# First pass of a graph network: per-node weight tables and a mask in place of gathered rows, with count blocks made inside the pass

## The edit

`node_products` is a new stage: for every node it multiplies the 16 features into the second-layer weights, which gives a table of 49 x 20 numbers per node in HBM (49 MB). In the new `send_count_pass` each tile of 128 edges loads the table rows of 8 nodes that follow its first `dst`, 49 partitions of 160 numbers, by an address read from a list in SBUF. TensorE multiplies with these 160 columns, and a mask of 8 columns per edge selects its node in VectorE's product. The gather of feature rows is gone. Edges are assigned to tiles in order, so that a tile's `dst` span is short. One count block a group is made in the pass, 625 of 800, and `count_subs` makes the other 175 ahead of it; `place_blocks` writes the keys of all blocks to HBM first. The counts are laid out by sub-chunks of 5 blocks, and `block_sums` reads them in that layout.

```diff
+WY = 8
+SUB = 5
+RECORD = 3 * SUB * TA
+HIDDEN = NGB // SUB - 35
...
+def node_products(nc, d, k):
+    nout, nodes, half, pairs = NV + NS, 250, N // 2, 4
...
+        chunks, lots = half // nodes, nout // 2
...
+                for n in range(chunks * lots):
+                    ch, lot, bank = n // lots, n % lots, n % pairs * 2
...
+                    for side in range(2):
+                        for jj in range(2):
+                            rows = at(side, jj)
+                            mm = nc.tensor.matmul(ps[LOW * side:LOW * side + LOW, bank + jj, 0:nodes], w2y[rows, 2 * lot + jj, :],
+                                                  xT[rows, ch * nodes:(ch + 1) * nodes], start=True, stop=True)
...
+def send_count_pass(nc, d, k):
...
+                def step(s, j, half, odd):
+                    g, slot, turn = group(s, j)
+                    if j == 0:
...
+                        sp.dma_start(keys[:, odd, :], d["block_keys"][:, bass.ds(s, 1), :].rearrange("p o n -> p (o n)")).then_inc(keys_in[odd], 16)
...
+                    at_least(sp, h_made, g - R + 1)
+                    sp.sem_inc(refills, 1)
+                    sp.dma_start(ea[0:FE, slot, :], d["ea_t"][one].rearrange("o f e -> (o f) e")[:, 0:UP * P]).then_inc(loaded[slot], 16)
+                    sp.dma_start(ea[LOW:LOW + FE, slot, 0:GE - UP * P], d["ea_t"][one].rearrange("o f e -> (o f) e")[:, UP * P:GE]
+                                 ).then_inc(loaded[slot], 16)
+                    for t in range(T):
+                        first = sp.value_load(k["tile_i"][0:1, bass.ds(g * T + t, 1)], min_val=0, max_val=N - WY)
+                        if t == 0:
+                            at_least(sp, w_made, (g - R + 1) * T)
+                            sp.sem_inc(prod_refills, 1)
+                        sp.dma_start(prods[LOW * (t % 2):LOW * (t % 2) + FE + 1, slot, t // 2, :],
+                                     d["products"][:, bass.ds(first, WY), :].rearrange("f n j -> f (n j)")).then_inc(prods_in[slot], 16)
+                    at_least(sp, msg_ready, g - R + 1)
+                    sp.sem_inc(unit_refills, 1)
+                    sp.dma_start(unit[:, slot, :, :], d["units"][one].rearrange("o p c -> (o p) c")).then_inc(unit_in[slot], 16)
+                    if j == R - 1 and (not isinstance(s, int) or s >= 2):
+                        store(s - 2, odd)
...
+                def weights(s, j, odd):
...
+                        nc.tensor.matmul(joined[:, (odd + j) % 2 * 2 + t % 2, t // 2 * wide:(t // 2 + 1) * wide],
+                                         hT[own, slot, t // 2 * P:(t // 2 + 1) * P], prods[own, slot, t // 2, :],
+                                         start=True, stop=True).then_inc(w_made, 1)
+                def count(b, half_slot):
...
+                    pe.wait_ge(pair_ready, b + 1)
+                    at_least(pe, evicted, b)
+                    for t in range(TA):
+                        for half in range(2):
+                            mm = nc.tensor.matmul(block_ps[:, half, :], hot_p[:, half_slot, t, 0:QA],
+                                                  hot_k[:, half_slot, t, half * HALF:(half + 1) * HALF], start=(t == 0), stop=(t == TA - 1))
...
+                def step(s, j, half, odd):
+                    weights(s, j, odd)
+                    rank(s, j, 1)
+                    front(s, j, 2)
+                    count(s * R + j - 1, (odd + j + 1) % 2)
...
+                def step(s, j, half, odd):
...
+                        nc.vector.tensor_tensor(prod[:, lot, :, :],
+                                                joined[:, parity * 2 + 1 - n, 0:tiles * wide].rearrange("p (t w o) -> p t o w", t=tiles, w=WY),
+                                                hot_w[:, parity, lot, :].unsqueeze(2).to_broadcast([P, tiles, nout, WY]), ALU.mult).then_inc(w_used, 1)
...
+                    multiply(0)
+                    multiply(1)
+                    locate(s, j, 1, (0,))
+                    mask(s, j, 1, 1 - parity)
+                    add_up(0)
+                    locate(s, j, 1, (1,))
+                    add_up(1)
+                    pair_parts(s, j, half, odd)
+                    pair_keys(s, j, odd, 0)
...
+                    locate(s, j, 1, (2, 3))
+                    pair_keys(s, j, odd, 1)
+                    pair_keys(s, j, odd, 2)
+                    pair_keys(s, j, odd, 3).then_inc(pair_ready, 1)
...
-        count_blocks(nc, d, k)
+        place_blocks(nc, d, k)
+        count_subs(nc, d, k, "blocks", HIDDEN, NGB // SUB - HIDDEN, True)
...
-                    send_pass(nc, d, k, 0)
+                    node_products(nc, d, k)
+                    send_count_pass(nc, d, k)
```

More of the change, by code:

```diff
@@ L158, in prepare @@
         low = c.sb("low", [NP, R])
+        tilef = c.sb("tilef", [NP, R, T])
+        tilei = c.sb("tilei", [NP, R, T], I32)
+        high_t = c.sb("high_t", [NP, R, T])
+        low_t = c.sb("low_t", [NP, R, T])
+        bad_t = c.sb("bad_t", [NP, 1])
         over = c.sb("over", [NP, R])
@@ L226, in _ @@
                 link(nc.vector.tensor_copy(basei[:, :], basef[:, :]))
+                dst_t = dst_nat[:, :].rearrange("q (j p t) -> q j t p", j=R, t=T)
+                link(nc.vector.tensor_scalar(tilef[:, :, :], dst_t[:, :, :, 0], float(N - WY), None, ALU.min))
+                link(nc.vector.tensor_copy(tilei[:, :, :], tilef[:, :, :]))
                 v.sem_inc(bases, 1)
@@ L233, in _ @@
                 link(nc.vector.tensor_tensor(over[:, :], over[:, :], low[:, :], ALU.add))
-                nc.vector.tensor_reduce(bad[:, :], over[:, :], AX.X, ALU.add).then_inc(bad_ready, 1)
+                nc.vector.tensor_reduce(high_t[:, :, :], dst_t, AX.X, ALU.max)
+                link(nc.vector.tensor_reduce(low_t[:, :, :], dst_t, AX.X, ALU.min))
+                link(nc.vector.tensor_tensor(high_t[:, :, :], high_t[:, :, :], tilef[:, :, :], ALU.subtract))
+                link(nc.vector.tensor_tensor(low_t[:, :, :], low_t[:, :, :], tilef[:, :, :], ALU.is_lt))
+                link(nc.vector.tensor_scalar(high_t[:, :, :], high_t[:, :, :], float(WY - 1), None, ALU.is_gt))
+                link(nc.vector.tensor_tensor(high_t[:, :, :], high_t[:, :, :], low_t[:, :, :], ALU.add))
+                link(nc.vector.tensor_reduce(bad_t[:, :], high_t[:, :, :].rearrange("q j t -> q (j t)"), AX.X, ALU.add))
+                link(nc.vector.tensor_reduce(bad[:, :], over[:, :], AX.X, ALU.add))
+                nc.vector.tensor_tensor(bad[:, :], bad[:, :], bad_t[:, :], ALU.add).then_inc(bad_ready, 1)
                 v.wait_ge(ev_in, 16)
@@ L639, in place_edges @@
         above = c.sb("above", [P, P])
-        src_in, counted, dve, x_loaded, x_split, x_stored = (
-            c.sem(y) for y in ("src_in", "counted", "dve", "x_loaded", "x_split", "x_stored"))
+        dst = c.sb("dst", [P, NG * T], I32)
+        first = c.sb("first", [P, NG * T])
+        src_in, dst_in, tiles_in, counted, dve, x_loaded, x_split, x_stored = (
+            c.sem(y) for y in ("src_in", "dst_in", "tiles_in", "counted", "dve", "x_loaded", "x_split", "x_stored"))
         with nc.Block() as block:
@@ L645, in _ @@
                 sp.dma_start(src[:, :], d["src_pos"]).then_inc(src_in, 16)
+                sp.dma_start(dst[:, :], d["dst_pos"]).then_inc(dst_in, 16)
+                sp.dma_start(first[:, :], d["tile_f"].partition_broadcast(P).rearrange("q o g -> q (o g)")).then_inc(dst_in, 16)
+                sp.dma_start(k["tile_i"][:, :], d["tile_i"]).then_inc(tiles_in, 16)
+                sp.wait_ge(tiles_in, 16)
                 sp.dma_start(x_in[:, :, :].rearrange("p a f -> p (a f)"), d["x"].rearrange("(p a) f -> p (a f)", p=NP)).then_inc(x_loaded, 16)
@@ L684, in _ @@
                 link(nc.vector.tensor_scalar(key[:, :], key[:, :], -1.0, None, ALU.mult))
+                v.wait_ge(dst_in, 32)
+                link(nc.vector.tensor_tensor(k["rel"][:, :], dst[:, :], first[:, :], ALU.subtract))
                 v.wait_ge(counted, 4)
@@ L1047, in _, with over_rounds @@
                     link(nc.vector.tensor_scalar(k["flag4"][:, :], most[:, :], float(MID), None, ALU.is_gt))
+def over_rounds(eng, step):
+    for s in range(3):
+        for j in range(R):
+            step(s, j, s // 2, s % 2)
+    with eng.Fori(1, ROUNDS // 2 - 1) as q:
+        for odd in (1, 0):
+            for j in range(R):
+                step(q * 2 + (2 - odd), j, q + (1 - odd), odd)
+    for s in range(ROUNDS - 2, ROUNDS):
+        for j in range(R):
+            step(s, j, s // 2, s % 2)
@@ new lines, in node_products, with at, move, _ @@
+def node_products(nc, d, k):
+    nout, nodes, half, pairs = NV + NS, 250, N // 2, 4
+    with Scope(nc, "products") as c:
+        xT = c.sb("xT", [P, half])
+        w2y = c.sb("w2y", [P, nout, LOW])
+        stage = c.sb("stage", [P, 2, nodes, nout])
+        ps = c.banks(8)[0]
+        loaded, made, moved_v, moved_a = (c.sem(x) for x in ("loaded", "made", "moved_v", "moved_a"))
```

(207 more changed lines are left out.)

259 lines of the change are left out of this document (253 added, 6 removed).

## What the kernel has to compute

```python
def _edge_weights(edge_attr, w1, b1, w2, b2):
    return jax.nn.relu(edge_attr @ w1 + b1) @ w2 + b2     # 48 -> 48 -> 320

w = _edge_weights(edge_attr, fc0_w1, fc0_b1, fc0_w2, fc0_b2)
wa = w[:, :NS * NS].reshape(E, NS, NS)                    # NS, NV = 16, 4
wb = w[:, NS * NS:].reshape(E, NS, NV)
x = node_attr[dst]
msg_s = jnp.einsum('ei,eij->ej', x, wa) * inv
msg_v = jnp.einsum('ei,eij,ec->ejc', x, wb, sh1) * inv    # sh1: unit vector of the edge
out = _seg_mean(jnp.concatenate([msg_s, msg_v.reshape(E, NV * 3)], axis=-1), src, N)
...
# later, three times: agg = segment_sum(norm[:, None] * h[row], col)   # row = src, col = dst
```

## Baseline

| quantity | value |
|---|---|
| median time of three runs | 14090.99 us (14089.79 to 14094.15) |
| profiled execution, own time | 14072.42 us |
| profiled execution, span | 14070.7 us |
| busy: PE, DVE, ACT, POOL | 10970.6, 9893.7, 4238.2, 6126.7 us |
| HBM read, written | 1029.49 MB, 366.26 MB |
| 2600 to 6100 us, nearly all first pass: busy PE, DVE, ACT, POOL | 2994.76, 3119.19, 2018.59, 2614.79 us of 3500 |
| same stretch: mean granted clock, traffic | 0.59, 49 GB/s |
| 950 to 2450 us, mostly count stage: busy PE, DVE | 1268.76, 1414.94 us of 1500 |

### Profiler output for the unedited kernel

How to read it: one execution, slowest core, us unless ns; L and a number is a source line. 1 busy time by engine, 2 the same in 40 slices (tenths; PEclk the granted TensorE clock), 3 DMA queues, 4 the chain that set the end, 5 groups by cost and what they waited for, 6 DMA issues and landing times. The chain is left out here.

```text
span 14070.7 us, 248347 instructions
## 1 busy us (share of the span) xinstructions
PE 10970.6 (78%) x55318; PEld 6014.3 (43%) x55318; DVE 9893.7 (70%) x19805; ACT 4238.2 (30%) x11457; POOL 6126.7 (44%) x6305
## 2 busy tenths in 40 slices
PE   2999968888888888844888888888883455999755
PEld 1333325555555555543444444444443333444533
DVE  6999989888888888888777777777778623111322
ACT  1444436555555555500222222222220000000000
POOL 1000007777777777710777777777771000000000
PEclk9999986555565555566655555555555676999677
DMA  4422222222222222222111111111113474555274
GB/s 188 199 109 127 109 106 50 49 49 49 49 49 49 49 49 49 49 94 88 47 43 44 44 43 44 44 43 44 44 43 117 182 296 168 191 195 192 95 295 203
DMA packets 1036222, 1398.00 MB, mean 99 GB/s; under 512 B 523535, under 2 KB 943731, under 8 KB 980965
## 3 DMA queue, kind: packets, MB, share of 16 engines
q1 hardware_dynamic: 825548, 1262.12, 26.2%
q0 software_dynamic: 210560, 134.55, 3.5%
HBM read 1029.49 MB, written 366.26 MB: 99 GB/s over the span
## 5 line engine op out<-in xcount | busy, mean ns | idle before, releaser
L778 POOL DMA_INDIRECT table<-send_msg,send_idx x6250 | 5988.4, 958 | 1953.0 <-issue 1594.1
L814 PE MATMUL send_joined<-fc_w,send_hT 49*128 49x320 f32 x12500 | 4083.0, 718 | 2.7 <-issue 0.7
L1010 DVE TENSOR_REDUCE send_msg<-send_prod 128x40 f32<-128x640 f32 (+1 forms) x2500 | 2449.9, 980 | 1091.9 <-DMA table<-send_msg,send_idx 1091.9
L1001 DVE TENSOR_TENSOR send_prod<-send_joined,send_xrow 128x640 f32<-128x640 f32 x2500 | 2471.9, 989 | 252.9 <-PE send_joined L814 183.7
L814 PEld LDWEIGHTS send_joined<-fc_w,send_hT 49*128 49x128 f32 x12500 | 2161.1, 306 | 950.5 <-issue 833.3
L793 PE MATMUL send_bank<-send_ea,fc_w 128*128 128x384 f32 x2500 | 1853.3, 841 | 169.6 <-DMA send_win<-x_terms 98.8
L1496 DVE TENSOR_TENSOR aggT<-aggT,dense_bank 128x20 f32 x2400 | 422.3, 176 | 2093.7 <-DVE aggT L1496 1574.9
L1399 PE MATMUL blocks_joined<-blocks_hot_k,blocks_hot_p 125*125 125x500 bf16 x6400 | 1590.4, 391 | 227.9 <-DVE blocks_hot_k L1383 125.3
L1480 PE MATMUL dense_bank<-dense_ring,terms 125*64 125x500 fp8e4 x9600 | 1193.6, 407 | 547.6 <-DVE aggT L1496 517.1
L861 ACT ACTIVATE send_hT<-send_bank,fc_b 128x384 f32<-128x384 f32 x1250 | 721.2, 577 | 2781.4 <-PE send_bank L793 2780.9
L1383 DVE TENSOR_SCALAR blocks_hot_k<-blocks_iota_k,blocks_key_now,blocks_weight_now 125x1000 bf16<-125x1000 f16 x3200 | 1518.7, 543 | 0.0
(11 more groups left out here) (266 smaller groups left out, 9382.0 us busy)
## 6 DMA issues: line engine op xcount, KB each, us to landing
dense_ring<-counts SPq DMA_DIRECT2D x384, 1562.5 KB
counts<-blocks_stage SPq DMA_DIRECT2D x32, 6250.0 KB
bucket_planes<-table SPq DMA_DIRECT2D x200, 560.0 KB
table<-send_msg,send_idx POOLq DMA_INDIRECT x6250
send_ea<-in_ea_t SPq DMA_DIRECT2D x1250, 72.0 KB
send_dst_q<-in_dst_rows SPq DMA_DIRECT2D x1250, 64.0 KB
send_ea<-in_ea_t SPq DMA_DIRECT2D x1250, 48.0 KB
table<-blocks_zeros POOLq DMA_DIRECT2D x20, 2800.0 KB
```

What stands on the lines that cost most here:

```text
L778: pool.indirect_dma_start(rows, bass.IndirectOffsetOnAxis(ap=idx[:, slot, t:t + 1], axis=0), msg[:, slot, t, at:msgw], None).then_inc(land ...
L814: nc.tensor.matmul(w_ps[:, t, 0:nin * nout], hT[own, slot, t // 2 * P:(t // 2 + 1) * P], w2[own, :], start=True, stop=True).then_inc(w_mad ...
L1001: nc.vector.tensor_tensor(prod[:, lot, :, :], w_ps[:, lot, 0:nin * nout].rearrange("p t (o i) -> p t o i", i=nin), xrow[:, slot, lot, 0:ni ...
L1010: nc.vector.tensor_reduce(msg[:, slot, LOTS[n], 0:nout], prod[:, LOTS[n], :, :], AX.X, ALU.add).then_inc(sums, 1)
```

## Timing with the edit

Slower: a run takes 7.7% more time than it did.

The kernel became slower: 15171.14 us (median of 4 runs, 15164.79 to 15173.63) against 14091.74 us, a ratio of 1.0765 with a 95% interval of 1.0747 to 1.0784. The profiled execution has a span of 15163.1 us, 1092 us more than the one before.

The account below looks back on a forecast made before the run. SyncE's queue was expected to bind the first pass at 8.6 us a group; 14,091 - 1,445 (count stage) + 1,430 (pass) + 470 (tables, key records, zeroing) = 14,546 us. It predicted 14,540 us, range 13,600 to 15,050 us.

Parts of the forecast that it names:

- Which queue would bind: First pass: SyncE's queue binds, with a register read and table load per tile, at 8.6 us a group against 6.3.
- The cost of the five table loads: SyncE in the first pass: five reads, gaps and issues of 0.33 us come to about 6.6 us a group.
- The 0.8 us given to a read: SyncE in the first pass: estimated register read, out of 1.17 us between the end of one issue and the next.
- the rest of SyncE's group: First pass: other loads, waits and a fifth of a store add 2 us, making 8.6 us a group.
- the sum of 14,546 us: Whole kernel: 14,091 - 1,445 + 1,430 + 470 us.
- The count stage: Ahead of the pass: moving 625 blocks out, at 2.31 us of VectorE busy time each, removes about 1,445 us.
- The table stage, key records and zeroing: Outside the pass: 350 us for 1,000 matmuls and 49 MB of stores, about 120 us for key records and zeroing.
- The way to the other side: First pass: cheap register reads let VectorE pace it at 7.0 us a group; kernel about 13,580 us; chance of faster 0.31.
- TensorE, also put near 7 us: First pass: TensorE loses half its weight columns, gains eight matmuls, and lands near 7 us a group.

## Review

### Why the prediction was right in direction and wrong in size

The main cause of the slowdown is SyncE's queue in the first pass. It reads a row from SBUF and issues a load for every tile, five times a group of 640 edges, and with 9.58 us of work a group (the pass took 6.31 us a group before) it has become the slowest of all engines; the next slowest, GpSimd with its scatters, needs about 6.5 us. SyncE stood 938 us waiting for free slots in this pass before the change and not at all after it; its one wait there, 24.6 us, is for the last count blocks. With the five reads alone left out the kernel took 13195.13 us in place of 15171.14, the pass fell to 6.45 us a group, and the waits for free slots were back (750.6 us).

*Which queue would bind.* That SyncE would limit the pass was said and is shown by the run without the reads. The cost of the five table loads was put at 6.6 us a group, and they take 6.6 us, 1.33 us each. The 0.8 us given to a read was an estimate without a row behind it: the read alone takes 0.43 us, and only with its address, check and spaces is it 0.77 us. The issue takes 0.31 us.

*The step that failed* is the rest of SyncE's group, put at 2 us, "the other loads, waits and a fifth of a store". It measured 9.58 - 6.6 = 3.0 us. A plain group, without store or jump, costs 8.4 to 8.5 us, so the other loads take 1.8 to 1.9 us and use up the estimate alone. About 1.1 us a group is beyond that, and of it the sum had only the share of a store. Over one turn of the loop, ten groups, the records show four parts: the jump back, 0.43 us a group (4.26 us a jump; before, a turn had five groups and its jump took 0.23 us); the store and the load of keys, 0.3 us; longer issues and one longer read just behind a store, 0.17 us; and four stops of 0.36 to 0.40 us inside the longer loop body, 0.13 us. Count blocks are part of it: with all of them made ahead, SyncE's pass takes 8.86 us a group, and with its loop body halved on top of that 8.61 us. A group of 9.58 us in place of 8.6 us makes (0.98 x 625) about 610 us, nearly all of the 625 us by which the sum of 14,546 us was short; the other misses below nearly cancel.

*The count stage* was to give back 1,445 us and gave 1,293. The time per block had been summed from the busy times of two groups of instructions that overlap, 2.31 us, where 1730 us over 800 blocks make 2.16; and the 175 blocks that stay take 437 us, 2.5 us each.

*The table stage, key records and zeroing* were put at 470 us; the stretch that holds the tables grew by 290 us. The 707 ns taken there for a matmul is the mean of one record, and each of these matmuls leaves two; the 1,000 matmuls of the table stage stand as 2,000 records, 214 us of TensorE's time in all. *The stages behind the pass* were left out of the sum and took 66 us more. With +2,044 us for the pass (1,430 was forecast), the sum is -1,293 - 14 + 290 + 2,044 + 66 = 1,093 us, against 455 us forecast, and the time came out above the range.

*The way to the other side* was said to be that reads are cheap, with 13,580 us (its own terms add up to about 13,550). With the reads left out the kernel took 13195.13 us: faster than the kernel before by 883 us. The pass was then not paced by VectorE at 7.0 us, as the forecast had it, but by GpSimd's scatters at 6.47 us, with VectorE busy for 5.85 us a group (3655 us over 625) and TensorE, also put near 7 us, for 4.9 (3055 us). The halved products and the count blocks in idle time are therefore a gain on the compute engines, which the queue that feeds them more than takes back. That kernel loads other rows than the result needs, so its time shows what the other engines allow and not what a complete kernel has been shown to reach.

*A rival that the trace suggests* is the counts' store: ScalarE waits 2246 us for it in the changed kernel. With all count blocks made ahead the pass was still 8.86 us a group, and with the reads left out and the store kept the wait was gone. It is an effect of the late issue.

### What to carry to other kernels

A queue that only issues transfers has a budget of its own, and busy times do not show it: count its instructions per step, here 0.5 us for a transfer whose address comes from the loop counter and 1.3 us for one whose address is read from memory, before trading compute for more and smaller loads. Whether it has become the limit is seen from its waits: here the queue that had waited 938 us for free slots waited for none, and with the reads left out it waited 750.6 us again. To settle it, leave the suspected instructions out and see whether the waits come back. A long wait of another engine for a store or a load says nothing against the transfer itself until one has looked at when it was issued.

### What the runs showed of the hardware that was not expected

A jump back in a loop can be dear, and the length of the body alone does not tell how dear. On SyncE in the first pass, from the branch to the next instruction (medians):

| kernel | instructions in the body | jump, us |
|---|---|---|
| before | 126 | 0.23 |
| all counts ahead, loop over one round | 245 | 0.23 |
| reads left out | 307 | 3.74 |
| all counts ahead | 488 | 2.44 |
| after | 505 | 4.26 |

The same shows in the DMA queues that fetch instructions (packets, MB, share). Before, and after the change:

```profile
q14 instruction: 64, 0.52, 0.0%
```

```profile
q14 instruction: 574, 4.70, 0.1%
```

With all counts ahead the queue moved 504 packets, and with SyncE's short loop in that kernel 144. The Trainium skill, page "Runtime: NRT & Kernel Launch", section "Instruction fetch mechanics", says that most engines hold two blocks of 256 instructions and that a taken branch to outside of them has to wait for a fetch. The runs agree with a fetch at the jump: by the start times in the packet records, each of the 59 slow jumps of SyncE in the changed kernel, with the reads left out and with all counts ahead has one packet of this queue within it, and of the 122 jumps in the kernel before and the 122 with the short loop none has one. In the size of a block they differ: a packet has 8 KB, and the short stops inside SyncE's loop bodies lie 128 instructions apart.

From that packet's start to the next instruction it is 1.5 to 1.6 us in all three kernels (medians 1.58, 1.61 and 1.53 us). What differs is the time from the branch to the packet's start: 2.68 us in the changed kernel, 2.11 us with the reads left out and 0.89 us with all counts ahead. In the first two SyncE issues the counts' store directly ahead of the jump, and in the third it issues none. That the fetch waits behind the store would explain why a body of 307 instructions costs more than one of 488; it was not tested apart.

VectorE shows that a loop of one length can have both kinds of jump: its loop in the three convolutions has 306 instructions before and after. Its jumps took 0.22 to 0.23 us (medians) in all three before; after, they took 0.22 us in the first, 3.63 us in the second and 3.02 us in the third, and each of the 28 slow ones has a packet of the same queue within it. The loop lies elsewhere in the longer program, which fits, but its place was not varied apart. VectorE's adds in these loops, which are the last link of each chunk, idle 65.7 us longer (2159.4 against 2093.7 us), as much as the stages behind the pass grew; that the jumps are the cause was not tested apart, and with all counts ahead, where one of the three loops has slow jumps, those stages took no longer than before.
